# Expert values from the plain weight and a low-rank product, beside the gate, and the pair's end on VectorE in 18 pieces

## The diff under test

The value weight of an expert layer is no longer made. Four loads (VW) bring the plain weight, converted, into SBUF. Four groups XV compute V x for all experts and 512 positions each, three of them in the tail before and one inside the gate; ScalarE copies them out. Each value group gets a ninth product, of these with the gated U. The gate is cut into three parts, with two value groups between the second and third and three after it, whose ninth products come later. The raw output-weight blocks are loaded earlier, and EO is worked among the value groups; the last four value groups go among the first pair's K and Q. The raw blocks of the first K and Q are loaded ahead of the gate. The division at a pair's end is cut into 18 pieces over nearly the whole next pair (8 reciprocals of 64 columns, 8 single copies, 2 products). In attention, in the second cycle of a pair, the first large item may go ahead of small ones.

```diff
-        elif k == "EV" and a[1] == 1:
-            if a[0] >= 6:
-                self.raw_next(L, grp.rel)
-            elif a[0] >= 1:
-                self.step("rl", L, ("O", a[0] - 1), "evicted", grp.rel)
+        elif k == "EO" and a[1] == 1 and a[0] < 2:
+            self.step("rl", L, ("O", a[0] + 6), "evicted", grp.rel)
...
-        for key in ("Uv", "Uk", "Uq", ("V", 6), ("V", 7)):
+        for key in ("Uv", "Uk", "Uq", ("K", 0, 0), ("Q", 0, 0)):
             P.step("rl", L, key, "projected", done)
...
                 e = min(heads, key=queue.index)
+                if cyc[k].tk == 1 and spare >= 1:
+
+                    e = heads[0]
...
-            if h == 1 and L == "a" and c.g.p < 6:
-                P.step("rl", "f1", ("V", c.g.p), "scored", c.pv)
+            if h == 1 and L == "a" and 1 <= c.g.p <= 4:
+                P.step("vw", "f1", c.g.p - 1, c.pv)
...
-            for i in range(10):
-                P.delay(1 + i * min(c.g.n - 2, 10) // 10, "gn", "gn", c.g, i)
+            for i in range(18):
+                P.delay(2 + i * (c.g.n - 3) // 18, "gn", "gn", c.g, i)
...
         its = o_items(L, tiles, "a")
+        if xv:
+
+            x = [Grp("XV", xv, (c,), ND, 1.0, "a") for c in range(3)]
+            its = its[:-2] + [x[0], its[-2], x[1], x[2], its[-1]]
...
-        P.step("gate", L, P.nv, P.na, P.ng)
-        P.step("rl", L, "Uo", "gate", 13)
-        P.step("rl", L, ("O", 5), "gate", 14)
-        P.step("rl", L, ("O", 6), "gate", 15)
-        P.dense([Grp("EV", L, (blk, j), 1, 1.0) for blk in range(ND) for j in range(2)])
+
+        vs = [Grp("V", L, (m, j), ND + 1, 1.0) for m in range(NT) for j in range(2)]
+        P.step("gt", L, 1, P.nv, P.na, P.ng)
+        P.dense([Grp("XV", L, (3,), ND, 1.0, "a")])
+        P.step("gate", L)
+        P.step("gt", L, 2)
+        for g in vs[:2]:
+            P.atoms(g, 0, ND)
+        P.step("gt", L, 3)
+        for g in vs[2:5]:
+            P.atoms(g, 0, ND)
+        for key, n in ((("O", 0), 1), (("O", 1), 2), (("O", 2), 2), ("Uo", 13), (("O", 3), 14), (("O", 4), 15)):
+            P.step("rl", L, key, "gate", n)
+        for g in vs[:5]:
+            P.atoms(g, ND, ND + 1)
+            P.advance()
+        P.dense([Grp("EK", L, (0, i), 4, 0.35) for i in range(2)])
+        P.dense([Grp("EQ", L, (0, 0, i), 4, 0.35) for i in range(2)])
+        P.dense(vs[5:10])
         P.count("ol", ("ol", L))
         P.step("o_load", L)
-        P.step("rl", L, ("O", 7), "gate", 16)
+        P.step("rl", L, ("O", 5), "gate", 16)
         items = []
-        items += [Grp("EK", L, (0, i), 4, 0.35) for i in range(2)]
-        items += [Grp("EQ", L, (0, 0, i), 4, 0.35) for i in range(2)]
-        for m in range(NT):
-            items += [Grp("V", L, (m, j), ND, 1.0) for j in range(2)]
-
         eo = [[Grp("EO", L, (blk, j), 1, 1.0) for j in range(2)] for blk in range(ND)]
-        for it in kq_items(L, 0, 0, (0, 1, 2, 3)):
-            items.append(it)
-            if it.kind in ("K", "Q") and eo:
+        for i, g in enumerate(vs[10:26]):
+            items.append(g)
+            if i % 2 == 0:
                 items += eo.pop(0)
-        for x in eo:
-            items += x
+
+        kq = {}
+        for g in kq_items(L, 0, 0, (0, 1, 2, 3)):
+            kq.setdefault(g.kind, []).append(g)
+        nk, nq = kq["NK"], kq["NQ"]
+        items += kq["K"] + nk[:1] + kq["Q"] + kq["EK"] + vs[26:27] + nk[1:]
+        items += vs[27:28] + kq["EQ"] + vs[28:29] + nq + vs[29:]
...
+    VW = KT[:, 2048:10240]
+    PX = KT[:, 10240:12288]
...
                 if k == "V":
                     m, j = a
+                    if i == ND:
+                        return mm(o, PX[:, m * 128:(m + 1) * 128], LU["v"][:, j * 512:(j + 1) * 512],
+                                  start=st, stop=sp)
...
+                if k == "XV":
+                    return mm(o, LVT["v"][:, i * 128:(i + 1) * 128], xt(L, i, a[0] * CH, CH),
+                              start=st, stop=sp)
...
+                    elif g.kind == "XV":
+                        s_.copy(PX[:, a[0] * CH:(a[0] + 1) * CH], BK[g.bank]).then_inc(aGE, 1)
...
-                    if i < 4:
+                    if i < 8:
                         v.wait_ge(vGE, 3 * g.gi)
-                        d = DN[:, i * 128:(i + 1) * 128]
+                        d = DN[:, i * 64:(i + 1) * 64]
                         chain(v_.reciprocal(d, d))
                         gn_at[i] = nself[0]
-                    elif i < 8:
-                        v.wait_ge(vSF, gn_at[3])
-                        cl = (i - 4) // 2
-                        for q in range(2 * (i % 2), 2 * (i % 2) + 2):
-                            q0 = 64 * cl + 32 * (q // 2)
-                            ins = v_.tensor_copy(RB[cl][32 * q:32 * q + 32, :], DN[q0:q0 + 32, :])
-                        chain(ins)
+                    elif i < 16:
+                        v.wait_ge(vSF, gn_at[7])
+                        cl, q = (i - 8) // 4, i % 4
+                        q0 = 64 * cl + 32 * (q // 2)
+                        chain(v_.tensor_copy(RB[cl][32 * q:32 * q + 32, :], DN[q0:q0 + 32, :]))
                         gn_at[i] = nself[0]
...
+                elif st[0] == "vw":
+                    _, L, q, pv = st
+                    if L == "f1":
+                        g.wait_ge(sPV, pv)
+                    else:
+                        g.wait_ge(sFL, at[("f", "bq", "b", 3, 7)])
+                    g_.dma_start(VW[:, q * 2048:(q + 1) * 2048].rearrange("q (i j) -> q i j", i=2),
+                                 dr["fWv"][q * 256:(q + 1) * 256, :].rearrange("(i q) j -> q i j", q=128)
+                                 ).then_inc(dVW, 16)
```

More of the change, by code:

```diff
@@ L541, in build_plan, with o_dense @@
     P.flush(upto=P.tick + 5)
-    def o_dense(L, tiles):
+    def o_dense(L, tiles, xv=None):
         its = o_items(L, tiles, "a")
+        if xv:
+            x = [Grp("XV", xv, (c,), ND, 1.0, "a") for c in range(3)]
+            its = its[:-2] + [x[0], its[-2], x[1], x[2], its[-1]]
         for g in its[:4]:
@@ L556, in tail @@
         P.step("att_off", P.nt, P.nv)
-        o_dense(L, list(range(8, NT)))
+        o_dense(L, list(range(8, NT)), "f1" if L == "a" else None)
     def ffn(L):
-        seq = [x for p in range(NP) for x in (("K", 0, p), ("Q", 0, p))] + [("Q", 1, 0), ("Q", 1, 1)]
+        seq = [x for p in range(1, NP) for x in (("K", 0, p), ("Q", 0, p))] + [("Q", 1, 0), ("Q", 1, 1)]
         for p in range(1, NP):
@@ L574, in ffn @@
             b_tail()
+        P.banks, P.turn = [7, 0, 1, 2, 3], 0
         P.count("gate", ("gate", L))
-        P.step("gate", L, P.nv, P.na, P.ng)
-        P.step("rl", L, "Uo", "gate", 13)
-        P.step("rl", L, ("O", 5), "gate", 14)
-        P.step("rl", L, ("O", 6), "gate", 15)
-        P.dense([Grp("EV", L, (blk, j), 1, 1.0) for blk in range(ND) for j in range(2)])
+        vs = [Grp("V", L, (m, j), ND + 1, 1.0) for m in range(NT) for j in range(2)]
[16 more added lines that the diff above has]
+        P.dense(vs[5:10])
         P.count("ol", ("ol", L))
         P.step("o_load", L)
-        P.step("rl", L, ("O", 7), "gate", 16)
+        P.step("rl", L, ("O", 5), "gate", 16)
         items = []
-        items += [Grp("EK", L, (0, i), 4, 0.35) for i in range(2)]
-        items += [Grp("EQ", L, (0, 0, i), 4, 0.35) for i in range(2)]
-        for m in range(NT):
-            items += [Grp("V", L, (m, j), ND, 1.0) for j in range(2)]
         eo = [[Grp("EO", L, (blk, j), 1, 1.0) for j in range(2)] for blk in range(ND)]
-        for it in kq_items(L, 0, 0, (0, 1, 2, 3)):
-            items.append(it)
-            if it.kind in ("K", "Q") and eo:
+        for i, g in enumerate(vs[10:26]):
+            items.append(g)
+            if i % 2 == 0:
                 items += eo.pop(0)
-        for x in eo:
-            items += x
+        kq = {}
[4 more added lines that the diff above has]
+        items += vs[27:28] + kq["EQ"] + vs[28:29] + nq + vs[29:]
         P.dense(items)
@@ L635, in b_layer @@
             if c == 3:
-                for blk in range(6):
-                    P.step("rl", "f2", ("V", blk), "projected", ("f", "bq", "b", 3, 7))
+                for q in range(4):
+                    P.step("vw", "f2", q, None)
             P.dense([Grp("bs", "b", (c, 0), ND, 1.0), Grp("bs", "b", (c, 1), ND, 1.0)])
@@ L653, in b_tail @@
     def b_tail():
-        o_dense("b", list(range(11, NT)))
+        o_dense("b", list(range(11, NT)), "f2")
     ffn("f1")
@@ L711, in build_program @@
     for x in "qkvo":
-        din(f"fVT{x}", [128, D])
+        din(f"fV{x}", [128, D])
         din(f"fU{x}", [128, D])
@@ L778, in build_program @@
     LU = {x: misc(1024) for x in "kqv"}
-    LVT["o"], LU["o"] = LVT["v"], LU["v"]
+    LVT["o"] = LVT["v"]
     SQ = misc(2048)
     DN = misc(1024).bitcast(F32)
-    PVF = [misc(1024).bitcast(F32) for _ in range(2)]
+    PVB16 = [misc(1024) for _ in range(2)]
+    PVF = [a.bitcast(F32) for a in PVB16]
```

(84 more changed lines are left out.)

1 line of the change is left out of this document (removed).

## What the kernel has to compute

```python
def _svd_moe(x, Wm, U, S, V, b, idx, gates):
    main = jnp.einsum('bsd,od->bso', x, Wm)
    Ug, Sg, Vg = (U[idx], S[idx], V[idx])
    xv = jnp.einsum('bsd,bkrd->bksr', x, Vg)
    xvs = xv * Sg[:, :, None, :]
    eo = jnp.einsum('bksr,bkor->bkso', xvs, Ug)
    expert = jnp.einsum('bkso,bk->bso', eo, gates)
    return main + expert + b
...
pooled = hidden_states.mean(axis=1)
h = jax.nn.relu(pooled @ gw1.T + gb1)
logits = h @ gw2.T + gb2
top_vals, top_idx = jax.lax.top_k(logits, TOPK)
gates = jax.nn.softmax(top_vals, axis=-1)
q = _svd_moe(hidden_states, qWm, ...) * SCALE
k = _svd_moe(hidden_states, kWm, ...)
v = _svd_moe(hidden_states, vWm, ...)
attn = jax.nn.softmax(jnp.einsum('bhsd,bhtd->bhst', q, k), axis=-1)
ctx = jnp.einsum('bhst,bhtd->bhsd', attn, v)
out = _svd_moe(ctx, oWm, ...)
```

## The kernel as it stood

| | before |
|---|---|
| time, median of 3 runs | 2557.98 us (2555.28 to 2560.3) |
| profiled execution | 2555.45 us |
| its span, slowest core (all cores) | 2553.9 us (2536.5 to 2553.9) |
| TensorE busy | 2187.3 us, 86% |
| ScalarE busy | 1504.3 us, 59% |
| VectorE busy | 1336.4 us, 52% |
| GpSimd busy | 626.4 us, 25% |
| mean granted TensorE clock, by core | 0.951 to 0.958 |

### Its profile

The page is one execution under the profiler, slowest core; times in us unless marked ns, Lnnn a source line. Parts: engine busy times, 40 slices in busy tenths (PEclk is TensorE's granted clock), DMA queues, the critical chain, the costliest instruction groups (busy, mean ns, idle before and its releaser), DMA issues.

```text
span 2553.9 us, 39739 instructions; the slowest of 8 cores (2536.5 to 2553.9 us)
## 1 busy us (share of the span) xinstructions
PE 2187.3 (86%) x13512; PEld 764.5 (30%) x13512; DVE 1336.4 (52%) x2011; ACT 1504.3 (59%) x1501; POOL 626.4 (25%) x758
## 2 busy tenths in 40 slices
PE   4878799988698989988988789996988899788887
PEld 2322222223342222222222244443422222222222
DVE  4377635556443444434455768885445454434444
ACT  1133477774006777788999333331057777899992
POOL 4244433433101111102221323332021211011112
PEclk9999999998799999999999899997999999999999
DMA  8111222223501000002122431135200000021013
GB/s 175 26 26 22 56 57 67 62 80 107 170 5 34 17 26 26 26 23 78 42 50 75 116 83 67 66 107 173 68 26 26 26 26 17 17 75 34 34 51 108
DMA packets 49571, 151.11 MB, mean 59 GB/s; under 512 B 6624, under 2 KB 8800, under 8 KB 49120
## 3 DMA queue, kind: packets, MB, share of 16 engines
q1 hardware_dynamic: 33984, 124.80, 14.4%
q0 software_dynamic: 13376, 23.07, 5.8%
q10 hardware_dynamic: 2016, 0.70, 0.1%
HBM read 138.06 MB, written 33.55 MB: 67 GB/s over the span
## 4 chain that ended last, share of the span: by engine, by line
PE 59%; DVE 13%; ACT 12%; issue 9%; DMA 3%; POOL 2%; ACTq 0%; DVEq 0%; SPq 0%; POOLq 0%
ACT MISC L1174 11%; PE psd L1079 10%; PE psx L1098 8%; PE psx L1008 6%; PE psx L1004 6%; PE psx L1113 6%; PE psx L1026 4%; PE psd L999 3%; PE psx L999 3%; PE psx L1034 3%; PE psd L1034 2%; DVE MISC L1355 2%; PE psd L1026 2%; PE psx L1012 1%; DVE STT L1376 1%
## 5 line engine op out<-in xcount | busy, mean ns | idle before, releaser
L1174 ACT ACTIVATE MISC<-psd,NEGC 128x1024 bf16<-128x1024 f32 (+3 forms) x1344 | 1388.9, 1083 | 656.4 <-PE psd L1081 640.2
L1079 PE MATMUL psd<-MISC,KT 64*128 64x512 bf16 (+3 forms) x1344 | 509.4, 381 | 98.3 <-ACT MISC L1174 89.4
L1081 PE MATMUL psd<-MISC,KT 64*128 64x512 bf16 (+3 forms) x1344 | 514.1, 385 | 0.0
L1098 PE MATMUL psx<-MISC,VT 128*64 128x512 bf16 (+3 forms) x1344 | 422.4, 389 | 19.9 <-POOL MISC L1567 8.1
L1100 PE MATMUL psx<-MISC,VT 128*64 128x512 bf16 (+3 forms) x1344 | 424.2, 391 | 0.0
L1079 PEld LDWEIGHTS psd<-MISC,KT 64*128 64x128 bf16 x1344 | 124.4, 93 | 609.2 <-issue 602.1
L1560 POOL TENSOR_TENSOR MISC<-KT 128x512 bf16<-128x512 bf16 x96 | 108.3, 1128 | 560.2 <-DVE KT L1262 502.1
L1560 POOL TENSOR_TENSOR MISC<-MISC 128x512 bf16<-128x512 bf16 x96 | 106.2, 1106 | 493.8 <-DVE MISC L1269 436.2
L1355 DVE COPY MISC<-MISC 32x512 f32<-32x512 f32 x384 | 221.2, 576 | 9.1
L1113 PE MATMUL psx<-MISC,ONESs 128*32 128x512 bf16 (+3 forms) x2688 | 217.3, 386 | 0.0
L1348 DVE RECIPROCAL MISC<-MISC 128x128 f32<-128x128 f32 x192 | 170.1, 922 | 4.7
(11 more groups left out here) (191 smaller groups left out, 2719.3 us busy)
## 6 DMA issues: line engine op xcount, KB each, us to landing
XB<-Xs SPq DMA_DIRECT2D x40, 512.0 KB, 4.1
MISC<-fWq SPq DMA_DIRECT2D x32, 512.0 KB, 3.5
Xs<-XA SPq DMA_DIRECT2D x24, 512.0 KB, 2.7
Xs<-XB SPq DMA_DIRECT2D x24, 512.0 KB, 2.7
XB<-xin SPq DMA_DIRECT2D x16, 512.0 KB, 6.2
XA<-xin SPq DMA_DIRECT2D x16, 512.0 KB, 4.5
MISC<-fWk SPq DMA_DIRECT2D x16, 512.0 KB, 3.5
y<-XB SPq DMA_DIRECT2D x16, 512.0 KB, 2.6
```

The costliest lines, as they stand in the source:

```text
L1079: mm(pd[:, s:CH], ks[0:64, :], q[0:64, cl * CH + s:(cl + 1) * CH], start=True, stop=True, tile_position=(0, 0))
L1081: mm(pd[:, CH + s:2 * CH], ks[64:128, :], q[64:128, cl * CH + s:(cl + 1) * CH], start=True, stop=True, tile_position=(64, 0)).then_inc(sSC, 1)
L1098: mm(PVB[cl][0:64, s:CH], va[:, 0:64], r[:, s:CH], start=(c.tk == 0), stop=lastk, tile_position=(0, 0))
L1174: s_.activation(r, pd, AF.Exp, bias=NEGC[:, col:col + 1], scale=sc).then_inc(aEX, 1)
```

## A guess before measuring

TensorE, with holes, was taken as the bound. Savings of 14 us in layer one and some 12 in layer two, with VectorE's 3.6 us cost against perhaps 5 us of shorter waits, gave net -27 us: 2531 us, range 2517 to 2546.

## On the chip

New time over old: 0.9748, so faster.

The changed kernel takes 2493.8 us against 2557.8 us: ratio 0.9748, 95% interval [0.9731, 0.9765], 64 us less. The forecast was 2531 us with a range of 2517 to 2546, so the way was right and the gain more than twice the forecast 27 us.

A forecast was written before the change was run, and what follows sets the result against it.

The forecast's parts named there:

- the value part: Gate's second product to first scores: value weight no longer made, saving 14 us in layer one, some 12 in layer two.
- sum of 96 us: Layer one, 664.94 us to the scores: x chunk, gate, value, keys, queries, output weight, clock, waits; 96 us against 110.0.
- The three groups of V x in the tail: Three of the four chunks of x go into tail holes such as the 3.38 us one.
- VectorE's pieces: Pair's end: a half reciprocal estimated at 540 ns, 0.6 us more a pair, shown only at six halves, 3.6 us.
- 5 us of shorter waits: VectorE's finer pieces: shorter waits for evictions, perhaps 5 us, set against their 3.6 us cost.
- The way to the other side: Attention: finer pieces delay evictions on 48 pairs by 1 us each, extra 14 us find no holes: 2575 us; slower 0.06.

## Afterwards

### Why the prediction was right in its way and wrong in size

The main cause of what it missed: the change of the order of work in the second cycle of a head pair (the first large group ahead of small ones), which the prediction left out of its sum, takes away a wait and a low clock in the first halves of the two expert attentions (f1 and f2). Alone it made them 15.1 and 12.6 us shorter and took the kernel from about 2558 to 2530.8 us. On top of the value part, which alone gave 2521, it took the kernel to 2491.0, which is all that the full change reaches (2493.8).

Point by point:

- The value part (values from the plain weight and a low-rank product) was to give 14 us in f1 and 12 in f2. Measured alone it shortened the stretch from the gate's second product to the first scores by 22.1 and 12.4 us and gave 2521 us. The work is as forecast: no weight to make, no wait for the key weight's load, value groups in the holes. Part of the gain is the clock's: the low clock cost 15.7 and 11.7 us of these stretches before, and 1.8 and 5.2 with the value part. f2's term was right. f1's was mis-sized by 8 us. Its sum of 96 us counted the last chunk of x (1.7 us), which is worked before the stretch begins; it took 8 us for the gate's products, of which the second takes 3.7 to 4.0 us on five of the eight cores of the changed kernel and not 6.96; and it took 4 us for the low clock, which costs 1.2 to 2.9 us behind that product. The stretches are 87.5 us on four cores, 89.2 on one and 91.4 to 91.6 on three.
- The three groups of V x in the tail were forecast to be free. They are better than free: with them left out, and their work with them, the kernel took 2502 to 2515 us. They keep the clock of the 13 us before the gate at 1.00, where it was 0.71 without them, so that the eight steps of the gate's first product start within 1.9 us and not 3.35. That they also decide the clock of the second product was my theory, and it fell.
- VectorE's pieces were forecast to cost 0.6 us more a pair, which shows only at six ends of halves, 3.6 us, against 5 us of shorter waits, a term that the prediction took from no row. The cost was mis-sized: a half reciprocal takes 512 ns, so eight cost 0.4 us more a pair by the means (0.14 by the busy sums, 176.6 against 170.1 us over 48 pairs), and at a half's end eight in a row take 3.43 us where four took 3.39. The gain was mis-sized too: the pieces alone gave 20 us, 15 of them in the first halves of the expert attentions, because the wait of a small group of the query weight for its eviction fell from 1.5 to 0.5 us and the clock stayed up.
- The step that failed is the one on attention. The prediction treated a pair's end as VectorE's time and gave shorter waits for evictions 5 us in all. In the kernel before, that small group waits 1.47 us at each of six pair starts in each expert first half, 8.8 us a half; and the prediction had nothing for what happens to the clock there. The low clock cost 10.2 and 8.5 us of the two halves, and with the order alone 1.7 and 3.0. So of the 15.1 and 12.6 us that the order took back, 8.5 and 5.5 are the clock's by this sum. The rest is mostly the wait, less some 3 us by which waits for ScalarE grew in f1 (from 14.7 to 17.8).
- Order and pieces overlap: each cures the same wait. Together they gave 24 us, where 27 and 20 were measured alone, and on top of the value part and the order the pieces give nothing (2493.8 with them, 2491.0 without): 4 to 5 us won in each half of causal attention, 5 lost in each expert first half. They lose there mainly because the norm products wait for evictions: 3.8 us in f1 on six cores, and none without the pieces, at a clock of 1.00 in both. The value part with the pieces and without the order was not run, so how near it would come to 2491 is not known. Why the pieces gain 4.3 us in the second half of causal attention is not shown.
- The way to the other side, that finer pieces delay evictions by 1 us on 48 pairs and the extra products find no holes (2575 us), did not come about as a whole. The 14 us of extra products in each layer found their holes, or a place where TensorE would have waited. A delay of evictions by the pieces is real, but it is the 3.8 us just named and not 1 us on every pair.

That TensorE's rate falls when it has stood still, and comes back only after work, is what the Trainium skill says in "TensorE: Matmul & The Clock Gate", section "What's actually happening": the low rate is the default and activity releases it. The traces here agree in the main: at the pair starts and in the tail, the granted clock went between 0.5 and 1.00, which are 1.2 and 2.4 GHz, and the same step of the gate took 0.48 or 0.27 us. They also show that a wait need not bring the fall: after the same wait of 1.47 us the clock fell at 74 pair starts and stayed at 1.00 at 22.

### What to carry to other kernels

A wait of TensorE costs more than itself where it lets the clock fall, as one of 1.47 us did here, three times in four: look at the granted clock in slices of 5 us beside the waits, and give a small group that needs a quick eviction a place where the evicting engine is free. Independent products put into the holes of a serial stretch can pay even when their work isn't saved elsewhere. When two parts of a change cure the same wait, measure each alone and both, for here one rule of ordering did more than eighteen pieces, and the two together less than their sum.

### What the runs showed of the hardware

Removing work made a kernel slower: 48 products less (24 in each expert layer), some 8 us more. The gate's second product, 32 f32 products of one column, takes either 3.7 to 4.0 or 6.8 to 7.0 us. With the old gate it took 6.95 to 6.96 us in all 64 cases (four kernels, eight cores, two layers); with the gate cut into three parts it differs between cores of one execution of the same program (in f1 of the changed kernel five cores have the short one, three the long), so a stage's time can stand at two values 4 us apart with nothing else changed. What decides between them was not found.
